# Re-timing side work around TensorE's pauses: layer-norm statistics, low parts on GpSimd, copies on ScalarE, a projection and a q read

## The chip, the cores and the metric

The kernel runs on one core of a Trainium2 chip. The metric is the device time of one execution in microseconds (us), the median of repeated runs. The core has five engines that each work through a queue of their own in program order and wait on semaphores: TensorE (PE, matrix products; PEld is its weight load), VectorE (DVE), ScalarE (ACT), GpSimd (POOL), and SyncE (SP), which issues the DMAs. An engine whose next instruction waits stands still, whatever is ready behind that instruction.

## The reference

A "macaron" block on x of shape (4, 512, 256), float32: half a gated feed-forward network (FFN), attention, and another half FFN, each on a layer norm of x.

```python
x = x + 0.5 * ffn(_layernorm(x))
x = x + attn(_layernorm(x))
x = x + 0.5 * ffn(_layernorm(x))

def ffn(x):      # weights are int32 codes: W = (wq - 128) * scale[:, None]
    return qlinear(silu(qlinear(x, gate)) * qlinear(x, up), down)   # hidden size 704

def attn(x):     # 16 query heads, 4 key/value heads, head size 16, causal
    q, k, v = x @ Wq, x @ Wk, x @ Wv
    q, k = rope(q), rope(k)
    return softmax(mask(q @ k.T / 4)) @ v @ Wproj
```

## The kernel before, in words

Work goes by chunks of 512 tokens, one for each of the four batches. Stage 0 is the first FFN (chunks 0 to 3), then comes attention (batches 0 to 3), then stage 2, the second FFN. Products are done in two or three matmuls on a high part (the value rounded to TensorE's fast float32 form) and a low part (what the rounding left): `xh, xl` for the normalised x, `hh, hl` for the hidden rows, `w3h, w3l` for the q/k/v weights.

**An FFN chunk** is six units i of 128 hidden rows (the last of 64). For each unit TensorE does `gate_up(i)`, ScalarE `silu`, VectorE `hidden` (tile `hf`), ScalarE `high_h` (`hh`), GpSimd `low_h` (`hl`), and TensorE `down(i)`, two units behind. `down(4)` and `down(5)` of a chunk come after the next chunk's `gate_up(0)`; those of chunk 3 come at the end of the stage. VectorE then scales the sum (`add_down`), and GpSimd adds it to x (`add_rows`).

**The layer norm** of a coming chunk is prepared beside it: VectorE `row_stats` (four `bn_stats`, four `bn_aggr`) and `row_sums`, GpSimd `deviation` (mean and 1/sqrt), VectorE `normalize` (four tiles `xn`; `xa`, which is named `ytok` in the profile, for batch 0's attention input), TensorE `transpose_x`, ScalarE `high_x`, VectorE `low_x`. GpSimd's `deviation(n)` waits for the statistics, `normalize(n)` for it.

**Batch 0 of attention** (`first_batch`, `FIRST`) is prepared inside chunks 1 to 3 of stage 0: layer norm, three projections (tile 0 keys and values, tiles 1 and 2 queries), a copy to `q_raw`, a DMA that swaps the halves (`q_swap`), `rope` in three steps, and a split into three bf16 parts: `high_q` (ScalarE), `rest_q` (GpSimd; VectorE in `first_q` for tile 1), `middle_q` (ScalarE), `low_q`. SyncE writes the parts to DRAM (`expand`) and reads them back as `qst` and `kst`.

**Attention** runs in slots of 11 units, written out by hand in `STEPS`; tables such as `HIGH_AT` name the (slot, unit) at which each engine's queue gets a step. In a slot TensorE does scores of one group of four heads (L636, L641), VectorE their maxima (`mneg`, L996). Two slots later TensorE repeats the scores with the maxima as extra rows of `qst` (`shifted`, L665, which alternates between two banks), ScalarE takes the exponential (`exps`, L1259), and a slot later TensorE multiplies by v (L680). The maxima reach `qst` by `copy_max` (ScalarE, `mT`) and `max_rows` on SyncE. The same tables place the preparation of the next batch: its q, k, v and ropes in slots 1 to 3.

A name such as `(2, 1)` in a table is (chunk, unit) in stage 0, and (slot, unit) in attention. `bank` is a PSUM bank; for chunks 1 and 3, `qst` in the profile is also the home of xh and xl.

Of the kernel before, what the change touches and what calls it, by code (L numbers as in the profile page):

```python
# [143 lines left out]
def build(nc, x, wq, wk, wv, wproj, w_gate, s_gate, w_up, s_up, w_down, s_down, rope, out):  # L144
    with ExitStack() as ctx:
# [180 lines left out]
        def _(sp):  # L326
# [65 lines left out]
            for b in range(B):  # L392
                following = b + 1 < B
                if b > 0:
                    read_q(b, 1)
                    max_rows(b - 1, 3)
                if following:
                    swap(b + 1, KV_TILE)
                if b > 0:
                    read_q(b, 2)  # L400
                max_rows(b, 0)
                if following:
                    swap(b + 1, Q_TILE)
                    write(b + 1, KV_TILE)
                if b > 0:
                    read_q(b, 3)
                if following:
                    read_k(b + 1)
                max_rows(b, 1)
                if following:  # L410
                    swap(b + 1, Q_TILE + 1)
                    write(b + 1, Q_TILE)
                max_rows(b, 2)
                if following:
                    read_q(b + 1, 0)
                    write(b + 1, Q_TILE + 1)
# [369 lines left out]
        def _(dve):  # L786
# [101 lines left out]
            def ffn(base, stage):  # L888
# [17 lines left out]
                def first_batch(c, i):  # L906
                    if (c, i) == (1, 2):
                        dve.wait_ge(x_done, PRIMED + X_PER_CHUNK)
                        row_stats(FIRST, 0)
                    if (c, i) == (1, 3):  # L910
                        row_sums(FIRST, 0)
                    if (c, i) == (1, 5):
                        for t in range(NT):
                            normalize_tile(FIRST, 0, t, xa)
                    if (c, i) == (2, 1):
# [5 lines left out]
                    if (c, i) == (3, 3):  # L921
                        row_stats(B + 1, 1)
                        row_sums(B + 1, 1)
                    if (c, i) == (3, 5):
                        normalize(B + 1, 1)

# [6 lines left out]
                def chunk(c, following, first=False):  # L933
                    n = c + base
                    nx = None if following is None else order(stage, c + 1)
                    ahead = (stage == 0 and c == 0) or (stage > 0 and c < B - 2)
                    hidden(n, 0)
                    for p in range(2 if c > 0 else 0):
                        add_down(stage, c - 1, p)
                        if p == 0 and stage == 0 and (c, 0) == FIRST_X_AT:  # L940
                            low_x(FIRST, xah, xal)
                    hidden(n, 1)
                    if first:
# [8 lines left out]
                    if following is not None and not first:  # L952
                        normalize(nx, following)
# [10 lines left out]
                    if following is not None:  # L964
                        low_x(nx, *x_parts(n + 1))
                    if first:
                        row_stats(nx + 1, c + 2)
                    elif ahead:
                        row_sums(nx + 1, c + 2)
# [3 lines left out]
                    if first:  # L973
                        row_sums(nx + 1, c + 2)
                    if stage == 0:
# [11 lines left out]
            def attention():  # L987
# [53 lines left out]
                def iteration(b):  # L1041
                    for slot, i in STEPS:
# [9 lines left out]
                        if present("x", b + 1):  # L1052
                            n, c = b + B + 2, (b + 2) % B
                            if (slot, i) == SUMS_AT:
# [50 lines left out]
        def _(act):  # L1105
# [91 lines left out]
            def ffn(base, stage):  # L1197
                def first_batch(at):
# [5 lines left out]
                    if at == FIRST_V_AT:  # L1204
                        copy_v(0, tr_bank[0])
                    for pos in range(2):
                        if at == FIRST_HIGH_AT[pos]:
                            high_q(0, pos)
                        if at == FIRST_MIDDLE_AT[pos]:
                            middle_q(0, pos)  # L1210
# [27 lines left out]
            def attention():  # L1238
# [52 lines left out]

                high_q(0, 2)
                middle_q(0, 2)
# [42 lines left out]
        def _(pool):  # L1336
# [82 lines left out]
            def ffn(base, stage):  # L1419
# [18 lines left out]

                deviations = {(0, 1): 1, (0, 5): 2, (1, 4): FIRST, (2, 1): B, (3, 4): B + 1} if stage == 0 else {(1, 5): 2 * B + 3}

                def chunk(c):
                    for i in range(HT):
                        low_h(c + base, i)
                        if i == 0 and c > 0:
# [4 lines left out]
                        if (c, i) in deviations:  # L1449
                            deviation(deviations[(c, i)])  # L1450
                        if stage == 0:
                            first_batch((c, i))

                for c in range(1 if stage else 0, B):
                    chunk(c)
                for p in range(1 if stage else 2):
                    add_rows(B - 1, p)

            def attention():
# [49 lines left out]

                rest_q(0, 2)  # L1510
                low_q(0, 2)
                for b in range(B + 1):
# [45 lines left out]
```

## Time and profile before

| | |
|---|---|
| median of 3 runs | 404.87 us (400.84 to 405.74) |
| the profiled execution | 401.78 us |
| its span, first to last instruction | 399.8 us |
| TensorE busy | 349.7 us, 87% of the span |
| VectorE, ScalarE, GpSimd busy | 272.2, 214.2, 233.7 us |
| granted TensorE clock, mean over the span | 0.952 |

The span is 1.98 us shorter than the profiled execution; what lies around it is taken as fixed. The granted clock is 1.00 at 2.4 GHz and 0.50 at 1.2 GHz. Stage 0's chunks 1 to 3 take 43 to 112 us of the span, batch 0 of attention 112 to 160 us, the rest of attention runs to about 327 us, and stage 2 to the end.

### The profile page before, as it was taken

Reading aid. Unit: us, or ns where it says so; the run is one execution under the profiler, and the core shown is the slowest. Engines: PE = TensorE matmul, PEld = TensorE weight load, DVE = VectorE, ACT = ScalarE, POOL = GpSimd, SP = SyncE. Lnnn points to the kernel's source line nnn. Section 1 sums busy time; section 2 is a strip of 40 time slices with the busy share of each in tenths; the row PEclk is TensorE's granted clock in tenths of the full one; section 3 lists DMA queues with packets and bytes.
Section 4 is the critical chain, followed back from the end, with each engine's and each line's share of the span. In section 5 each row is a group of like instructions: output and inputs, shape, how many; then the busy total and the mean of one; then the engine's idle time right before and its main releaser. Section 6 shows DMA issues by size and latency. Waiting matters only on the chain.

```text
span 399.8 us, 6671 instructions
## 1 busy us (share of the span) xinstructions
PE 349.7 (87%) x2375; PEld 240.1 (60%) x2375; DVE 272.2 (68%) x555; ACT 214.2 (54%) x385; POOL 233.7 (58%) x267
## 2 busy tenths in 40 slices
PE   1889898979679685999989999999999899999991
PEld 1778777868556342555455554544555379888881
DVE  4867597865776895669857798588876454676522
ACT  2666443473321384567755676566656773454450
POOL 6125855977761678567784687843312453657652
PEclk9999898998966699899999999999999999999998
DMA  8900000212605342324432254402100000101011
GB/s 266 289 5 1 1 2 0 55 26 79 199 21 163 106 128 79 101 66 148 147 92 71 68 158 137 144 18 47 36 3 3 1 2 0 54 2 52 0 54 56
DMA packets 24322, 28.78 MB, mean 72 GB/s; under 512 B 5088, under 2 KB 20448, under 8 KB 24288
## 3 DMA queue, kind: packets, MB, share of 16 engines
q1 hardware_dynamic: 24288, 28.33, 23.8%
q8 instruction: 21, 0.34, 0.4%
q14 instruction: 13, 0.11, 0.1%
HBM read 13.44 MB, written 11.53 MB: 62 GB/s over the span
## 4 chain that ended last, share of the span: by engine, by line
PE 39%; POOL 18%; DVE 7%; ACT 7%; DMA 6%; issue 5%; SPq 4%; POOLq 0%; DVEq 0%; ACTq 0%
PE bank L436 12%; PE bank L438 8%; PE bank L680 5%; DMA q_swap<-q_raw 5%; PE bank L440 4%; POOL hl L1416 3%; PE bank L665 3%; POOL parts L1398 3%; ACT pT L1259 3%; POOL q_swap L1400 3%; SPq L378 3%; PE bank L636 3%; POOL q_swap L1403 3%; DVE mneg L996 3%; POOL xn L1379 2%
## 5 line engine op out<-in xcount | busy, mean ns | idle before, releaser
L996 DVE TENSOR_REDUCE mneg<-bank 128x1 f32<-128x384 f32 (+3 forms) x176 | 106.7, 636 | 39.4 <-PE bank L641 38.8
L1259 ACT ACTIVATE pT<-bank 128x512 f32<-128x512 f32 x160 | 89.9, 595 | 43.0 <-PE bank L665 42.8
L1416 POOL TENSOR_TENSOR hl<-hf,hh 128x512 fp32r<-128x512 f32 (+1 forms) x48 | 63.1, 1316 | 64.5 <-ACT hh L1195 64.3
L636 PE MATMUL bank<-kst,qst 96*128 96x128 bf16 (+3 forms) x256 | 66.1, 319 | 7.7 <-DMA qst<-expand 3.1
L1467 POOL TENSOR_SCALAR_AFFINE_SELECT pT<-pT 128x512 f32<-128x512 f32 x64 | 39.8, 637 | 54.5 <-ACT pT L1259 54.4
L665 PE MATMUL bank<-qst,kst 99*128 99x512 bf16 (+3 forms) x256 | 61.3, 304 | 6.5 <-ACT pT L1259 4.0
L885 DVE SCALAR_TENSOR_TENSOR hf<-bank,s_gu,sg 128x512 f32<-128x512 f32 (+1 forms) x48 | 35.6, 744 | 37.8 <-ACT sg L1185 24.6
L436 PE MATMUL bank<-dh,hh 128*128 128x256 f32 (+1 forms) x192 | 49.1, 290 | 10.5 <-POOL hl L1416 10.5
L636 PEld LDWEIGHTS bank<-kst,qst 96*128 96x128 bf16 x256 | 23.5, 103 | 50.1 <-DVE mneg L996 25.8
L1195 ACT ACTIVATE hh<-hf 128x512 fp32r<-128x512 f32 (+1 forms) x48 | 30.2, 630 | 37.5 <-DVE hf L885 37.4
L440 PE MATMUL bank<-dh,hl 128*128 128x256 f32 (+1 forms) x192 | 47.3, 281 | 0.0
L680 PE MATMUL bank<-pT,vtok 128*32 128x128 f32 (+3 forms) x512 | 47.1, 444 | 0.0
L436 PEld LDWEIGHTS bank<-dh,hh 128*128 128x128 f32 (+1 forms) x192 | 36.6, 190 | 14.4 <-POOL hl L1416 12.9
L1185 ACT ACTIVATE sg<-bank,s_gu 128x512 f32<-128x512 f32 (+1 forms) x48 | 32.8, 686 | 23.1 <-PE bank L438 21.5
L641 PE MATMUL bank<-causal_b,ident_b 128*128 128x128 bf16 (+2 forms) x176 | 45.1, 256 | 0.0
L440 PEld LDWEIGHTS bank<-dh,hl 128*128 128x128 f32 (+1 forms) x192 | 36.6, 191 | 1.1
L436 PE MATMUL bank<-qst,guh 128*128 128x512 f32 x88 | 36.9, 420 | 0.0
L438 PE MATMUL bank<-qst,guh 128*128 128x512 f32 x88 | 36.4, 414 | 0.0
L436 PE MATMUL bank<-xh,guh 128*128 128x512 f32 x88 | 36.2, 411 | 0.0
L438 PE MATMUL bank<-xl,guh 128*128 128x512 f32 x88 | 34.8, 395 | 0.0
L665 PEld LDWEIGHTS bank<-qst,kst 99*128 99x128 bf16 x256 | 20.0, 98 | 23.4 <-ACT pT L1259 13.2
L820 DVE TENSOR_SCALAR xn<-X,mean,rstd 128x256 f32<-128x256 f32 x32 | 23.0, 780 | 5.4 <-POOL rstd L1371 5.4
(147 smaller groups left out, 605.4 us busy)
## 6 DMA issues: line engine op xcount, KB each, us to landing
qst<-expand SPq DMA_DIRECT2D x16, 384.0 KB, 4.0
expand<-parts SPq DMA_DIRECT2D x12, 384.0 KB, 3.0
q_swap<-q_raw SPq DMA_DIRECT2D x24, 128.0 KB, 2.4
expand<-parts SPq DMA_DIRECT2D x12, 256.0 KB, 3.2
X<-L_attn_x_dram SPq DMA_DIRECT2D x1, 1536.0 KB, 9.5
expand<-parts SPq DMA_DIRECT2D x12, 128.0 KB, 3.5
kst<-expand SPq DMA_DIRECT2D x4, 384.0 KB, 3.6
out_dram<-X SPq DMA_DIRECT2D x3, 512.0 KB, 2.9
```

The source lines that it names most:

```text
L436: pe.matmul(acc, ah, bh, start=start, stop=False, skip_group_check=check)
L438: last = pe.matmul(acc, ah, bl, start=False, stop=(stop and al is None), skip_group_check=check)
L440: last = pe.matmul(acc, al, bh, start=False, stop=stop, skip_group_check=check)
L636: pe.matmul(acc[:, keys * a:keys * a + keys], qst[0:QROWS, 4 * g + h, P * j:P * j + P], kst[0:QROWS, b % 2, g, 0:keys], start=(a == 0), st ...
L641: pe.matmul(diagonal, ident_b[:, :], causal_b[:, 0:n, :], start=False, stop=True, skip_group_check=True).then_inc(s_ready, 1)
L665: last = pe.matmul(p_bank[w % P_BANKS][:, col:col + n], kst[0:QROWS + PARTS, b % 2, g, P * kt:P * kt + P], qst[0:QROWS + PARTS, 4 * g + h, ...
L680: last = pe.matmul(pv_bank[VW * h:VW * h + VW, P * kt:T], vtok[:, kt, g, :], pT[:, g % 2, u, col:col + T - P * kt], start=(kt == 0), stop= ...
L885: dve.scalar_tensor_tensor(hf[0:rows, i % 2, :], gu_bank[u][0:rows, :], s_gu[0:rows, s:s + 1], sg[0:rows, i % 2, :], ALU.mult, ALU.mult).t ...
L996: dve.tensor_reduce(mneg[:, g % 2, heads[0]:heads[-1] + 1, j], acc[:, 0:keys * len(heads)].rearrange("p (a k) -> p a k", k=keys), AX.X, AL ...
L1259: act.activation(pT[:, g % 2, i, :], p_bank[w % P_BANKS][:, :], ACT.Exp, scale=float(HD) ** -0.5).then_inc(exp_done, 1)
L1416: pool.tensor_tensor(hl[0:rows, i, :], hf[0:rows, i % 2, :], hh[0:rows, i, :].bitcast(F32), ALU.subtract).then_inc(hl_done, 1)
L1467: pool.affine_select(out=view, in_=view, compare_op=ALU.is_ge, fill=0.0, base=0, pattern=[[0, count], [1, P]], channel_multiplier=-1).then ...
```

## The change

No instruction is added or removed; the same ones stand elsewhere in the queues of all five engines. The core of the diff:

```diff
-SUMS_AT, STATS_AT, ... = (1, 5), ...
+FIRST_SUMS_AT, SUMS_AT, STATS_AT, ... = (0, 8), (1, 5), ...
-HIGH_AT = [(pos + 1, 4) for pos in range(TILES)]
-REST_AT = [(pos + 1, 5) for pos in range(TILES)]
-MIDDLE_AT = [(pos + 1, 6) for pos in range(TILES)]
-LOW_AT = [(pos + 1, 7) for pos in range(TILES)]
+HIGH_AT = [(pos + 1, 6) for pos in range(TILES)]
+REST_AT = [(pos + 1, 7) for pos in range(TILES)]
+MIDDLE_AT = [(pos + 1, 8) for pos in range(TILES)]
+LOW_AT = [(pos + 1, 9) for pos in range(TILES)]
-FIRST_X_AT = (2, 0)
-FIRST_PROJECT_AT = [(2, 1), (2, 2), (2, 3)]
+FIRST_X_AT = (2, 1)
+FIRST_PROJECT_AT = [(2, 2), (2, 2), (2, 3)]
-FIRST_HIGH_AT = [(2, 4), (3, 0)]
-FIRST_MIDDLE_AT = [(3, 0), (3, 2)]
-FIRST_KV_AT = [(2, 2), (2, 2), (2, 2), (2, 4), (3, 0)]
-FIRST_Q_AT = [(2, 5), (2, 5), (2, 5), (3, 1), (3, 2)]
+FIRST_HIGH_AT = [(2, 5), (2, 4), (3, 4)]
+FIRST_MIDDLE_AT = [(3, 0), (3, 0)]
+FIRST_KV_AT = [(2, 2), (2, 2), (2, 3), (2, 5), (3, 0)]
+FIRST_Q_AT = [(2, 3), (2, 3), (2, 3), (2, 5), (3, 0)]
-PROJECTIONS_POOL_AT = [(1, 1), (1, 2), (1, 5)]
-FIRST_ROPE_AT = [(3, 3), (3, 4), (3, 5)]
+PROJECTIONS_POOL_AT = [(1, 1), (1, 2), (2, 4)]
+FIRST_ROPE_AT = [(3, 1), (3, 2), (3, 2)]
...
                     swap(b + 1, Q_TILE + 1)
                     write(b + 1, Q_TILE)
+                    read_q(b + 1, 0)
                 max_rows(b, 2)
                 if following:
-                    read_q(b + 1, 0)
                     write(b + 1, Q_TILE + 1)
...
-                deviations = {(0, 1): 1, (0, 5): 2, (1, 4): FIRST, (2, 1): B, (3, 4): B + 1} if stage == 0 else ...
+                deviations = {(0, 1): 1, (1, 0): 2, (1, 5): FIRST, (2, 1): B, (3, 2): B + 1} if stage == 0 else ...
...
+                if stage == 0:
+                    rest_q(0, 2)
+                    low_q(0, 2)
                 for p in range(1 if stage else 2):
                     add_rows(B - 1, p)
```

`high_q(0, 2)` on ScalarE moves from the start of attention to (3, 4), and `middle_q(0, 2)` stays there. On GpSimd `deviation` now comes ahead of `add_rows` and the weight split of its unit.

On VectorE, in stage 0: the statistics of chunk 2 move behind unit 5 of chunk 0 and the sums behind unit 0 of chunk 1; chunk 2's `normalize` is cut in two pairs of tiles; the FFN of chunk 2 begins ahead of batch 0's `normalize`. Before (from the last `low_x` of chunk 0 to the end of chunk 1):

```order
L826 TENSOR_TENSOR qst<-bank,qst 128x512 x2
L793 BN_STATS stats<-X 128x6 x4
L800 BN_AGGR mv<-stats 128x2 x4
L885 SCALAR_TENSOR_TENSOR hf<-bank,s_gu,sg 64x512
L806 TENSOR_REDUCE part_sum<-X 128x64
L809 TENSOR_REDUCE row_sum<-part_sum 128x4
L885 SCALAR_TENSOR_TENSOR hf<-bank,s_gu,sg 128x512
L869 TENSOR_TENSOR delta<-bank,sd_half 128x512
L869 TENSOR_TENSOR pT<-bank,sd_half 128x512
L885 SCALAR_TENSOR_TENSOR hf<-bank,s_gu,sg 128x512 x2
L820 TENSOR_SCALAR xn<-X,mean,rstd 128x256 x4
L793 BN_STATS stats<-X 128x6 x4
```

and now:

```order
L826 TENSOR_TENSOR qst<-bank,qst 128x512 x2
L885 SCALAR_TENSOR_TENSOR hf<-bank,s_gu,sg 64x512
L793 BN_STATS stats<-X 128x6 x4
L800 BN_AGGR mv<-stats 128x2 x4
L885 SCALAR_TENSOR_TENSOR hf<-bank,s_gu,sg 128x512
L806 TENSOR_REDUCE part_sum<-X 128x64
L809 TENSOR_REDUCE row_sum<-part_sum 128x4
L869 TENSOR_TENSOR delta<-bank,sd_half 128x512
L869 TENSOR_TENSOR pT<-bank,sd_half 128x512
L885 SCALAR_TENSOR_TENSOR hf<-bank,s_gu,sg 128x512
L820 TENSOR_SCALAR xn<-X,mean,rstd 128x256 x2
L885 SCALAR_TENSOR_TENSOR hf<-bank,s_gu,sg 128x512
```

Each `hf` (`hidden`) now stands ahead of a piece of side work that it stood behind.

On GpSimd, in chunk 3, before (from unit 1's `low_h` to the first steps of attention; L1398, L1400, L1403 are the three steps of `rope`, L1407 `rest_q`, L1411 `low_q`, L1437 `add_rows`):

```order
L1416 TENSOR_TENSOR hl<-hf,hh 128x512 x3
L1398 TENSOR_TENSOR parts<-q_raw,cs 128x512
L1416 TENSOR_TENSOR hl<-hf,hh 128x512
L1368 TENSOR_TENSOR mean<-row_sum,inv_c 128x4
L1369 TENSOR_TENSOR veps<-mv,eps 128x4
L1371 TENSOR_TENSOR rstd<-veps,neg_half 128x4
L1400 TENSOR_TENSOR q_swap<-q_swap,cs 128x512
L1416 TENSOR_TENSOR hl<-hf,hh 64x512
L1403 TENSOR_TENSOR q_swap<-parts,q_swap 128x512
L1437 TENSOR_TENSOR X<-X,delta 128x512
L1437 TENSOR_TENSOR X<-X,pT 128x512
L1407 TENSOR_TENSOR q_swap<-q_swap,parts 128x512
```

and now, with its line numbers 8 higher:

```order
L1406 TENSOR_TENSOR parts<-q_raw,cs 128x512
L1424 TENSOR_TENSOR hl<-hf,hh 128x512
L1376 TENSOR_TENSOR mean<-row_sum,inv_c 128x4
L1377 TENSOR_TENSOR veps<-mv,eps 128x4
L1379 TENSOR_TENSOR rstd<-veps,neg_half 128x4
L1408 TENSOR_TENSOR q_swap<-q_swap,cs 128x512
L1411 TENSOR_TENSOR q_swap<-parts,q_swap 128x512
L1424 TENSOR_TENSOR hl<-hf,hh 128x512 x2
L1424 TENSOR_TENSOR hl<-hf,hh 64x512
L1415 TENSOR_TENSOR q_swap<-q_swap,parts 128x512
L1419 TENSOR_TENSOR parts<-q_swap,parts 128x512
L1445 TENSOR_TENSOR X<-X,delta 128x512
```

The ropes and the deviation now stand ahead of the `low_h` of unit 3, nothing stands between those of units 3, 4 and 5, and tile 2's `rest_q` and `low_q` come ahead of `add_rows`.

On ScalarE, in slot 3 of batch 0, before (L1129 `high_q`, L1133 `middle_q`, L1251 `copy_max`):

```order
L1259 ACTIVATE pT<-bank 128x512 x8
L1129 ACTIVATE parts<-q_swap 128x512
L1259 ACTIVATE pT<-bank 128x512 x2
L1251 ACTIVATE mT<-bank 48x128
L1133 ACTIVATE parts<-q_swap 128x512
```

and now:

```order
L1268 ACTIVATE pT<-bank 128x512 x8
L1260 ACTIVATE mT<-bank 48x128
L1138 ACTIVATE parts<-q_swap 128x512
L1268 ACTIVATE pT<-bank 128x512 x2
L1142 ACTIVATE parts<-q_swap 128x512
```

The exponentials of units 4 and 5 and the copy of the maxima now stand ahead of `high_q`, which waits for the rope.

## Rows read from the trace of the kernel before

**Rows 1.** Waits of TensorE, 40 to 165 us: releaser, us in total, times, longest.

```profile
PE bank L436 <- POOL hl L1416: 9.1, 6, 2.7
PE bank L665 <- ACT pT L1259: 3.2, 3, 1.9
PE bank L636 <- DMA qst<-expand: 3.1, 1, 3.1
PE bank L636 <- DVE xl L1029: 1.9, 1, 1.9
PE bank L665 <- DMA qst<-mT: 1.7, 1, 1.7
PE bank L636 <- DVE mneg L996: 1.6, 2, 1.4
PE bank L436 <- DVE xl L1029: 1.1, 1, 1.1
PE bank L473 <- DVE ytok L820: 1.0, 1, 1.0
```

**Rows 2.** Busy time by stretch: length, PE, PEld, DVE, ACT, POOL, granted clock, DMA.

```profile
44.30:47.70 3.40, 3.40 (x10) 2.62 (x9) 1.29 (x2) 1.45 (x3) 3.10 (x3) 0.51 0.00 0
...
109.10:115.90 6.80, 5.93 (x28) 4.73 (x29) 6.03 (x9) 0.63 (x1) 5.23 (x5) 0.50 0.03 11
...
119.30:126.20 6.90, 6.09 (x22) 4.05 (x23) 3.16 (x7) 1.20 (x2) 0.00 (x0) 0.51 0.75 236
...
163.70:330.00 166.30, 159.37 (x1308) 87.28 (x1307) 123.56 (x279) 109.95 (x210) 93.04 (x124) 1.00 0.24 69
```

**Rows 3.** Groups of instructions, 40 to 160 us: count, busy, mean ns, idle before.

```profile
L885 DVE SCALAR_TENSOR_TENSOR hf<-bank,s_gu,sg 128x512 f32<-128x512 f32 (+1 forms) x19 | 14.1, 742 | 11.6 <-ACT sg L1185 6.4 <-issue 3.5 <-PE bank L438 1.7
L820 DVE TENSOR_SCALAR xn<-X,mean,rstd 128x256 f32<-128x256 f32 x12 | 12.5, 1102 | 2.3 <-POOL rstd L1371 2.3
...
L1416 POOL TENSOR_TENSOR hl<-hf,hh 128x512 fp32r<-128x512 f32 (+1 forms) x19 | 25.5, 1341 | 17.4 <-ACT hh L1195 17.4
```

**Rows 4.** Timeline of VectorE: start, us, instructions, idle before.

```profile
32.80 2.35 DVE L820 TENSOR_SCALAR xn<-X,mean,rstd 128x256 f32<-128x256 f32 x4
...
61.65 3.35 DVE L820 TENSOR_SCALAR ytok<-X,mean,rstd 128x256 f32<-128x256 f32 x4 [1.33 <-POOL rstd L1371]
```

**Rows 5.** Timeline of TensorE, chunks 2 and 3.

```profile
89.90 0.38 PE L436 MATMUL bank<-dh,hh 64*128 64x256 f32 x1 [2.56 <-POOL hl L1416]
...
100.29 0.39 PE L438 MATMUL bank<-qst,guh 128*128 128x512 f32 x1
100.52 0.39 PE L436 MATMUL bank<-qst,guh 128*128 128x512 f32 x1
...
109.97 0.58 PE L436 MATMUL bank<-dh,hh 64*128 64x256 f32 x1 [2.71 <-POOL hl L1416]
```

**Rows 6.** Timelines of GpSimd, ScalarE and VectorE at the start of batch 0.

```profile
85.80 2.37 POOL L1407 TENSOR_TENSOR q_swap<-q_swap,parts 128x512 f32<-128x512 f32 x1
...
116.48 0.63 ACT L1133 ACTIVATE parts<-q_swap 128x512 bf16<-128x512 f32 x1 [4.55 <-POOL q_swap L1407]
...
123.61 1.89 DVE L996 TENSOR_REDUCE mneg<-bank 128x1 f32<-128x512 f32 x3 [3.18 <-PE bank L641]
```

**Rows 7.** Timeline of SyncE's DMA issues.

```profile
95.56 1.57 SPq L359 DMA_DIRECT2D expand<-parts  x3
...
105.34 0.86 SPq L372 DMA_DIRECT2D qst<-expand  x2
...
156.35 0.52 SPq L372 DMA_DIRECT2D qst<-expand  x1
...
195.54 1.97 SPq L359 DMA_DIRECT2D expand<-parts  x3
203.58 1.81 SPq L378 DMA_DIRECT2D qst<-mT  x3
```

**Rows 8.** DMA issues by kind, whole run: count, KB, median us to landing.

```profile
qst<-expand SPq DMA_DIRECT2D x16, 384.0 KB, 4.0
```

More of the change, by code:

```diff
@@ L906, in first_batch @@
                 def first_batch(c, i):
-                    if (c, i) == (1, 2):
+                    if (c, i) == (1, 3):
                         dve.wait_ge(x_done, PRIMED + X_PER_CHUNK)
                         row_stats(FIRST, 0)
-                    if (c, i) == (1, 3):
+                    if (c, i) == (1, 5):
                         row_sums(FIRST, 0)
[L912 to L915, printed above, removed]
+                    if (c, i) == FIRST_X_AT:
+                        low_x(FIRST, xah, xal)
                         row_stats(order(0, B - 1), B - 1)
@@ L920, in first_batch @@
                             first_q(step)
-                    if (c, i) == (3, 3):
+                    if (c, i) == (3, 1):
                         row_stats(B + 1, 1)
+                    if (c, i) == (3, 2):
                         row_sums(B + 1, 1)
-                    if (c, i) == (3, 5):
-                        normalize(B + 1, 1)
+                    if c == 3 and i in (3, 4):
+                        for t in (2 * i - 6, 2 * i - 5):
+                            normalize_tile(B + 1, 1, t)
                 def find_low():
@@ L937, in chunk @@
                     hidden(n, 0)
+                    if stage == 0 and c == 1:
+                        row_sums(nx, following)
+                    if stage == 0 and c == 2:
+                        for t in range(NT):
+                            normalize_tile(FIRST, 0, t, xa)
                     for p in range(2 if c > 0 else 0):
                         add_down(stage, c - 1, p)
-                        if p == 0 and stage == 0 and (c, 0) == FIRST_X_AT:
-                            low_x(FIRST, xah, xal)
+                    if stage == 0:
+                        first_batch(c, 0)
                     hidden(n, 1)
+                    if stage == 0 and c == 1:
+                        for t in range(2):
+                            normalize_tile(nx, following, t)
                     if first:
@@ L951, in chunk @@
                     hidden(n, 2)
-                    if following is not None and not first:
+                    if stage == 0 and c == 1:
+                        for t in range(2, NT):
+                            normalize_tile(nx, following, t)
+                    elif following is not None and not first:
                         normalize(nx, following)
@@ L965, in chunk @@
                         low_x(nx, *x_parts(n + 1))
-                    if first:
-                        row_stats(nx + 1, c + 2)
-                    elif ahead:
+                    if ahead and not first:
                         row_sums(nx + 1, c + 2)
@@ L1053, in iteration @@
                             n, c = b + B + 2, (b + 2) % B
-                            if (slot, i) == SUMS_AT:
+                            if (slot, i) == (SUMS_AT if b > 0 else FIRST_SUMS_AT):
                                 row_sums(n, c)
@@ L1205, in first_batch @@
                         copy_v(0, tr_bank[0])
-                    for pos in range(2):
+                    for pos in range(TILES):
                         if at == FIRST_HIGH_AT[pos]:
                             high_q(0, pos)
-                        if at == FIRST_MIDDLE_AT[pos]:
+                        if pos < 2 and at == FIRST_MIDDLE_AT[pos]:
                             middle_q(0, pos)
@@ L1437, in add_rows @@
                     pool.tensor_tensor(rows, rows, delta[p][:, :, :], ALU.add).then_inc(x_done, 1)
[L1439 removed]
+                deviations = {(0, 1): 1, (1, 0): 2, (1, 5): FIRST, (2, 1): B, (3, 2): B + 1} if stage == 0 else {(1, 5): 2 * B + 3}
                 def chunk(c):
@@ L1443, in chunk @@
                         low_h(c + base, i)
+                        if (c, i) in deviations:
+                            deviation(deviations[(c, i)])
                         if i == 0 and c > 0:
@@ L1455, in ffn @@
                     chunk(c)
+                if stage == 0:
+                    rest_q(0, 2)
+                    low_q(0, 2)
                 for p in range(1 if stage else 2):
```

9 lines of the change are left out of this document (2 added, 7 removed).

## The prediction

> **What bounds the kernel now.** I read the clock and the busy time by stretch first, then TensorE's waits, and only then the timelines of the engines it waits for. From 163.7 to 330 us TensorE is busy 159.4 of 166.3 us at full clock [rows 2]: it is the bound there, and little is to be had. Between 40 and 165 us it is not. There it stands still for 9.1 + 3.2 + 3.1 + 1.9 + 1.7 + 1.6 + 1.1 + 1.0 = 22.7 us in 16 pauses [rows 1], and in seven stretches its clock is at the lower of its two levels: four of 3.4 us and three of 6.8 us, of which three stand in [rows 2]. Each of them starts some us after pauses of 1.4 us or more; pauses of 0.8 us alone were followed by none. In those seven TensorE is busy about 30 us (for instance 3.40, 5.93 and 6.09) at half speed, which costs half of that, 15 us. So 22.7 + 15 = 37.7 us is what a perfect order could give back at most.
>
> Who ends the pauses: in stage 0 nearly always GpSimd's `low_h` (9.1 us in 6 pauses, up to 2.7 [rows 1, 5]); at the start of batch 0 a `low_x` that waits for ScalarE, which itself sits 4.55 us before `middle_q(0, 2)` waiting for GpSimd [rows 6]; then VectorE's maxima, the DMA of the maxima rows, the exponentials (three pauses, 1.9 the longest) and, at the start of batch 1, the read of q, 3.1 us.
>
> **The change, part by part.** Nothing is added, so the cost is in what waits behind what. My unit prices: a 512-column matmul starts 0.23 us after the one before at full clock (100.29 to 100.52, [rows 5]), so a `gate_up` of eight is 1.84 us and a projection of six 1.4; a `hidden` 0.74 busy, some 0.67 in a row; a `low_h` and every other full-width GpSimd operation 1.3 (1.34 with what delays it) [rows 3]; a `normalize` tile 0.6 alone (2.35 for four), 0.84 to 1.1 beside GpSimd [rows 3, 4]. An instruction handed from engine to engine I give 0.05 to 0.1 us. With these I went through the new order from 40 us on. The old pauses all change; the ones I find in their place are these.
>
> Chunk 0 to 1: unit 5's `hf` no longer stands behind the statistics, which frees about 0.5 of 1.4 us; 0.9 is left. In chunk 1 `hf` of unit 3 comes after two tiles instead of after four and the statistics (3 to 4 us earlier). `down(1)` then waits for its `low_h`, since `deviation` and two `add_rows` (1.4 + 2.6) are ahead of it: 0.3.
>
> Chunk 2: batch 0's `normalize` now follows a chain of `low_h` 1.3, `deviation` 1.4 and four tiles 3.3 [rows 4], together 6.0, of which TensorE covers 4.4 with the rest of two `gate_up` and two `down`: a pause of 1.5 ahead of the transposes where 1.0 was. The next: the `low_x` behind `add_down` and `hidden`, 0.6. The moved projection costs TensorE nothing by itself. VectorE is the bound from here to the end of the chunk; at the turn to chunk 3 remain 0.7 (for `low_x`) and 1.0 (for `low_h(5)`, with the moved `wpl` split, 1.3, ahead of it) in place of 2.56 [rows 5].
>
> Chunk 3: GpSimd is the bound. From `low_h(4)` of chunk 2 on it has 18 full-width operations and a deviation before the last `low_h`, 18 x 1.3 + 1.4 = 24.8 us, and now two steps of the rope and the deviation stand ahead of `low_h(3)`. ScalarE at its start waits in `middle_q(0, 0)` for `rest_q`, with `hh(0)` queued behind: 1.8 us in which GpSimd is idle, partly the idle time it must have anyway. TensorE's pauses: 1.9 for `low_h(1)`, 3.1 for `low_h(3)`, 1.6 for `low_h(5)`. That is more than the 0.8 and 2.7 of before. The first scores then wait for q: the write of the key parts went out at 95.56 and the read of q at 105.34, landing 4.0 later [rows 7, 8], 14 us in all; in the new order the last low part of tile 0 is ready about 92 to 93, so q lands at 106 to 107 against an end of chunk 3 near 106: 1.2.
>
> So far 0.9 + 0.3 + 1.5 + 0.6 + 0.7 + 1.0 + 1.9 + 3.1 + 1.6 + 1.2 = 12.8 us of pauses.
>
> Slots 0 and 1 of batch 0: here VectorE is the bound, 7 us of maxima and 0.7 of splitting them for each slot, and a moved row sum of 1.4 us. Since `high_q(0, 2)` is done in chunk 3 and `xn` ready, ScalarE copies xh at once; the 4.55 us wait and the 3.2 us in which VectorE stood before 123.61 [rows 6] go. From the first scores to the first `shifted` I get 17.5 us for 12.0 us of TensorE's work: 5.5 of pauses.
>
> Slots 2 and 3: the exponentials of units 4 and 5 no longer stand behind `high_q`, so the three pauses for them go. The q read went out at 156.35, after `max_rows`; ahead of it, it goes as soon as its write has landed. But `low_q` now stands behind two masks. I get q landed within 1 us of when TensorE comes to batch 1: 0.8 of pause, not 3.1. Later batches gain some 0.7 in small waits that are outside the 22.7 us.
>
> Sum: 12.8 + 5.5 + 0.8 = 19.1 us of pauses against 22.7, which is only 3.6 us less, and 0.7 later; and 15 us if no slow stretch came back: 19.3. But five of my pauses are of 1.5 us or more, some of them in pairs, and the rows show slow stretches behind such ones. I charge four stretches of 3.4 us at half of that, 6.8, and 2 us for operations that delay each other: GpSimd's `rest_q` took 2.37 beside VectorE [rows 6], and two of VectorE's steps now run beside the rope. 19.3 - 6.8 - 2 = 10.5 us. Bounds: clock from none coming back (0) to all (15); the delays from 0 to 5, by 1.1 us more for each of some five pairs.
>
> VectorE's tile takes 0.6 us alone and up to 1.1 beside GpSimd [rows 3, 4]: that is the row. The Trainium skill's page "SBUF — State Buffer" (section "SBUF: two separate sides") says that the two share a port pair under an exclusive lock, where the loser waits for the whole instruction. By it each of the sixteen tiles could cost a whole GpSimd operation, some 0.2 us more than the row, and my sum would be near 394; the row is of the same kind, so by that rule the trace agrees, and I keep the row's price.
>
> **The forecast.** Against the profiled execution's own 401.78 us: 401.8 - 10.5 = 391.3. The median of the runs shown is 3.1 above the profiled one, with runs 5 us apart; I take 391.5 for the median, since fewer slow stretches leave less to vary.
>
> **Rivals.** *The clock holds.* If the pauses of 1.5 to 3.1 us come out shorter, no slow stretch comes back: 401.8 - 19.3 + 2 = 384.5. For it: after 165 us full clock holds through many pauses of 0.2 to 0.5. Against: GpSimd's load in chunk 3.
>
> *The pauses only move.* Chunk 3's pauses are larger, the clock falls behind each of them, and batch 0 starts slow as it does now. Then of 15 us of clock 10 to 12 come back and the rest is the 3.6 less 2: 401.8 - 5 = 397 (395 to 402). For it: GpSimd's queue in chunk 3 is no shorter, and the write and read of q set the start of batch 0. If in addition the write lands late and q's pause at batch 1 stays, it is 400.
>
> *Slower: the maxima rows behind q's read.* SyncE now waits for the landing of `write(b + 1, 1)` with `max_rows(b, 2)` queued behind, and TensorE's `shifted` of that group waits for those rows. In batch 1 the write was out by 197.5 and the maxima rows went at 203.58 [rows 7]; two masks and a later `high_q` move the write by some 1 to 2 us, and its landing I put at about q's 4.0 [rows 8]. So SyncE is free again at about 203, and the DMA of q (4.0 us [rows 8]) runs beside the small ones. It decides from about 4 us of further delay on. At 8 us, three batches would each lose 3.5 us and a slow stretch of 1.7 behind it, 15.6: 401.8 + 15.6 = 417 if stage 0 gives nothing, 407 with the forecast's gain.
>
> **How the numbers follow.** Forecast 0.52, clock holds 0.18, pauses only move 0.27, slower 0.03. The range 384.5 to 399 leaves out half of the first rival's own spread and the end of the second. About 2%, 8 us, is what a measurement of this kernel tells from no change: faster by more needs under 396.8, which the forecast and the first rival meet nearly always, and the second sometimes: 0.74; within 2% 0.23; slower 0.03.
>
> **What would show it.** Right: chunk 1 without a slow stretch; TensorE at batch 0's first scores about 106 to 108 instead of 112; the longest pauses in chunk 3 for `low_h(3)`; no ScalarE wait for GpSimd at batch 0's start; batch 1 begun by about 143 to 149 instead of 160.5, with q's wait under 1 us. Wrong: as many slow stretches between 40 and 165 us as now; pauses for `mT` rows in slots 0 of batches 1 to 3; or a batch 0 that starts no earlier than 110.

## The result, and the profile after

The changed kernel took 395.82 us (median of 10 runs, 394.89 to 399.75), the kernel before 401.47 us on the same chip (10 runs, 399.08 to 407.1). The ratio is 0.9896 [0.9867, 0.9924]: a gain of 1.0%, or 5.65 us by the medians, where 10.5 was forecast. The gain is clear of zero and the time lies in the forecast range, but the forecast was about twice what came. The profiled execution took 398.27 us (span 396.3), against 401.78 (399.8) before.

Waits of TensorE after the change, 40 to 165 us, in the columns of [rows 1]:

```profile
PE bank L436 <- POOL hl L1424: 6.6, 4, 2.9
PE bank L592 <- POOL xn L1387: 5.3, 1, 5.3
PE bank L665 <- DMA qst<-mT: 1.9, 2, 1.3
PE bank L636 <- DVE mneg L1005: 1.7, 3, 1.3
PE bank L665 <- ACT pT L1268: 1.4, 3, 0.7
PE bank L436 <- DVE xl L1038: 0.9, 1, 0.9
PE bank L436 <- DVE qst L826: 0.6, 2, 0.4
PE bank L473 <- DVE ytok L820: 0.5, 1, 0.5
PE bank L636 <- issue: 0.2, 1, 0.2
```

They sum to 19.1 us, exactly the sum of the prediction, and for a different reason. The read of q (3.1 us), `low_x` of batch 0 (1.9) and part of `low_h` are gone. In their place stands one line that the prediction does not have: 5.3 us for `xn`, batch 1's normalized token rows, made by GpSimd.

TensorE's timeline after: the low parts of the hidden vectors at chunks 2 and 3, the first scores of batch 0 and of batch 1, and the transposes of `xn`:

```profile
84.20 0.38 PE L436 MATMUL bank<-dh,hh 64*128 64x256 f32 x1 [1.34 <-POOL hl L1424]
...
101.19 0.38 PE L436 MATMUL bank<-dh,hh 128*128 128x256 f32 x1 [2.92 <-POOL hl L1424]
...
105.53 0.39 PE L436 MATMUL bank<-dh,hh 64*128 64x256 f32 x1 [1.51 <-POOL hl L1424]
...
107.06 0.61 PE L636 MATMUL bank<-kst,qst 96*128 96x128 bf16 x4
...
144.33 0.39 PE L636 MATMUL bank<-kst,qst 96*128 96x128 bf16 x4
...
151.99 1.09 PE L592 MATMUL bank<-ident,xn 128*128 128x128 f32 x4 [5.30 <-POOL xn L1387]
```

Batch 0 is begun at 107.06 and batch 1 at 144.33, with no wait for q. Before, they were at 111.97 and 160.45. So TensorE led by 16.1 us at batch 1's first scores, and 7.7 us later, at the transposes of `xn`, by 12.2 us (164.22 before). That wait alone does not say why it is so long; GpSimd's timeline does:

```profile
142.02 1.16 POOL L1415 TENSOR_TENSOR q_swap<-q_swap,parts 128x512 f32<-128x512 f32 x1 [0.15 <-ACT parts L1138]
143.13 1.23 POOL L1478 TENSOR_SCALAR_AFFINE_SELECT pT<-pT 128x512 f32<-128x512 f32 x2
144.32 1.16 POOL L1419 TENSOR_TENSOR parts<-q_swap,parts 128x512 bf16<-128x512 f32 x1
145.88 1.02 POOL L1379 TENSOR_TENSOR rstd<-veps,neg_half 128x4 f32<-128x4 f32 x1
147.00 4.84 POOL L1387 TENSOR_SCALAR xn<-X,mean,rstd 128x256 f32<-128x256 f32 x4
```

and the same step of the kernel before:

```profile
159.13 4.84 POOL L1379 TENSOR_SCALAR xn<-X,mean,rstd 128x256 f32<-128x256 f32 x4
```

There it ended at 164.0, just before TensorE wanted it at 164.22. The row has no wait because the 3.1 us for q, ahead of it, held TensorE back. Busy time by stretch, after (columns as in [rows 2]), shows that GpSimd works almost without a break from batch 0's slot 1 up to these tiles, and where the slow clock stands:

```profile
40.90:85.60 44.70, 41.42 (x236) 34.99 (x236) 37.48 (x67) 22.53 (x38) 35.26 (x33) 1.00 0.08 19
85.60:89.10 3.50, 3.50 (x10) 2.68 (x10) 1.89 (x4) 2.06 (x4) 2.06 (x2) 0.51 0.00 0
106.10:112.90 6.80, 6.58 (x32) 4.62 (x31) 5.06 (x9) 1.82 (x3) 4.28 (x5) 0.50 0.37 130
...
120.70:152.00 31.30, 22.09 (x164) 11.12 (x165) 25.49 (x56) 19.21 (x36) 28.94 (x32) 0.98 0.44 132
...
150.50:157.30 6.80, 5.31 (x23) 2.59 (x24) 2.30 (x5) 1.69 (x3) 2.77 (x5) 0.50 0.02 5
...
191.50:198.30 6.80, 6.33 (x33) 3.39 (x37) 2.95 (x6) 3.08 (x7) 1.16 (x1) 0.50 0.13 42
```

GpSimd is busy 28.94 of 31.30 us. Chunk 1's slow stretch is gone. Up to 165 us, 3.5 + 6.8 + 6.8 us are at the lower level, with 3.50 + 6.58 + 5.31 = 15.4 us of work in them: 7.7 us lost, where seven stretches lost 15 before. The last row is new: between 165 and 330 us there was none in the trace of before [rows 2].

The waits of TensorE behind 165 us (to 330), which the prediction called 0.7 us of gain. Before:

```profile
PE bank L592 <- DVE ytok L1023: 1.4, 3, 0.5
PE bank L592 <- POOL xn L1379: 1.1, 2, 0.6
```

and after:

```profile
PE bank L592 <- POOL xn L1387: 3.1, 2, 1.6
PE bank L592 <- DVE ytok L1032: 3.0, 3, 1.8
PE bank L636 <- DVE mneg L1005: 2.2, 2, 1.1
```

All waits of this stretch together rose from some 6.4 to 10.7 us, and the new slow stretch costs half of its 6.33, 3.2 us. The lead over the kernel before follows: 12.2 us at batch 1's `xn`, 9.7 at the start of its slot 1 (163.78 against 173.49), 3.5 at the end. So in these two executions nearly two thirds of what the kernel had won by then was given back, nearly all of it in batches 1 and 2. (The profiled execution is 2.5 us above the median of its kernel, so the loss of a usual execution may be smaller; the experiments size it.)

Why the maxima (`mneg`) came late there shows in VectorE's timeline, with GpSimd's rope at 186.41 (1.27 us) and 187.64 (1.28 us) beside it:

```profile
186.47 1.24 DVE L1019 CAST mpart<-m_rest 128x16 bf16<-128x16 f32 x1
187.74 1.20 DVE L1021 TENSOR_TENSOR mpart<-m_rest,mpart 128x16 bf16<-128x16 f32 x1
...
189.60 0.34 PE L636 MATMUL bank<-kst,qst 96*128 96x384 bf16 x1 [1.10 <-DVE mneg L1005]
191.97 1.09 PE L592 MATMUL bank<-ident,ytok 128*128 128x128 f32 x4 [1.76 <-DVE ytok L1032]
```

Two operations on 16 columns, which take 0.17 us elsewhere, took 1.24 and 1.20 us: as long as the GpSimd operations beside them. TensorE, at the end of that queue, then paused for 1.10 and for 1.76 us, and its clock fell.

Where the clock falls changes from execution to execution. A second profile of the very same kernel (395.10 us) has the same pause of 1.34 us at the end of chunk 2 and no slow stretch behind it, and behind 165 us it lost 1.7 us to the clock where this one lost 3.2.

### The profile page after: what moved, and what is told of

It is laid out like the page before. It is cut to its first block, busy times and chain, and to the rows that moved or that the text cites. A ratio compares the mean times of both kernels' runs of the same rounds, so it can differ in the third digit from the quotient of the medians.

```text
span 396.3 us, 6656 instructions
## 1 busy us (share of the span) xinstructions
PE 343.4 (87%) x2360; PEld 234.8 (59%) x2375; DVE 275.6 (70%) x555; ACT 215.4 (54%) x385; POOL 232.5 (59%) x267
## 4 chain that ended last, share of the span: by engine, by line
PE 44%; POOL 14%; DVE 13%; issue 6%; ACT 3%; DMA 1%; SPq 1%; POOLq 0%; DVEq 0%; ACTq 0%
PE bank L436 9%; PE bank L680 8%; PE bank L438 6%; PE bank L636 6%; PE bank L665 5%; DVE mneg L1005 5%; PE bank L440 4%; POOL hl L1424 3%; POOL xn L1387 3%; PE bank L592 3%; PE bank L641 1%; POOL parts L1419 1%; POOL rstd L1379 1%; DVE xn L820 1%; ACT pT L1268 1%
## 5 line engine op out<-in xcount | busy, mean ns | idle before, releaser
L636 PE MATMUL bank<-kst,qst 96*128 96x128 bf16 (+3 forms) x256 | 64.9, 313 | 4.7 <-DVE mneg L1005 3.9
L680 PE MATMUL bank<-pT,vtok 128*32 128x128 f32 (+3 forms) x512 | 48.7, 457 | 0.0
L436 PEld LDWEIGHTS bank<-dh,hh 128*128 128x128 f32 (+1 forms) x192 | 36.2, 189 | 12.2 <-POOL hl L1424 10.4
L641 PE MATMUL bank<-causal_b,ident_b 128*128 128x128 bf16 (+1 forms) x161 | 38.4, 239 | 0.0
L436 PE MATMUL bank<-qst,guh 128*128 128x512 f32 x88 | 36.1, 410 | 0.4 <-DVE qst L826 0.4
L438 PE MATMUL bank<-qst,guh 128*128 128x512 f32 x88 | 35.5, 403 | 0.0
L665 PEld LDWEIGHTS bank<-qst,kst 99*128 99x128 bf16 x256 | 21.0, 100 | 18.5 <-ACT pT L1268 6.9
```

Of the source, the lines that this page charges most:

```text
L436: pe.matmul(acc, ah, bh, start=start, stop=False, skip_group_check=check)
L438: last = pe.matmul(acc, ah, bl, start=False, stop=(stop and al is None), skip_group_check=check)
L636: pe.matmul(acc[:, keys * a:keys * a + keys], qst[0:QROWS, 4 * g + h, P * j:P * j + P], kst[0:QROWS, b % 2, g, 0:keys], start=(a == 0), st ...
L641: pe.matmul(diagonal, ident_b[:, :], causal_b[:, 0:n, :], start=False, stop=True, skip_group_check=True).then_inc(s_ready, 1)
L665: last = pe.matmul(p_bank[w % P_BANKS][:, col:col + n], kst[0:QROWS + PARTS, b % 2, g, P * kt:P * kt + P], qst[0:QROWS + PARTS, 4 * g + h, ...
L680: last = pe.matmul(pv_bank[VW * h:VW * h + VW, P * kt:T], vtok[:, kt, g, :], pT[:, g % 2, u, col:col + T - P * kt], start=(kt == 0), stop= ...
```

## The experiments

The kernels were measured in three sessions; those of one session shared a chip and the runs of the kernel before: the first four (before 401.80 us, 13 runs), the next four (401.02, 7 runs) and the last four (401.51, 11 runs). Each time is a median, each ratio that to the kernel before.

**The change again, and its two parts.** The change falls into stage 0 (statistics, deviations, first projection) and attention (`HIGH_AT` to `LOW_AT` two units later, the q read ahead of the maxima rows, the earlier row sums).

> The changed kernel once more, as the measure for the three run beside it. Both theories: about 4 to 6 us under the kernel before, with TensorE waiting about 5 us at the start of batch 1 for GpSimd's xn.

Measured: 395.38 us, 0.9838 [0.9767, 0.9909]. TensorE's timeline of this second profile of the changed kernel, at the turn to chunk 3 and at `low_h(1)` of chunk 3:

```profile
84.42 0.38 PE L436 MATMUL bank<-dh,hh 64*128 64x256 f32 x1 [1.34 <-POOL hl L1424]
...
93.61 0.38 PE L436 MATMUL bank<-dh,hh 128*128 128x256 f32 x1 [1.31 <-POOL hl L1424]
```

From 85 to 90 us its granted clock was 1.00; in the first profile it was 0.51 from 85.6 to 89.1, and the second of these pauses was missing.

```diff
# stage 0's part alone: the attention part is undone
-HIGH_AT = [(pos + 1, 6) for pos in range(TILES)]
+HIGH_AT = [(pos + 1, 4) for pos in range(TILES)]
 ... (REST_AT to 5, MIDDLE_AT to 6, LOW_AT to 7 likewise)
-                    read_q(b + 1, 0)
                 max_rows(b, 2)
                 if following:
+                    read_q(b + 1, 0)
-                            if (slot, i) == (SUMS_AT if b > 0 else FIRST_SUMS_AT):
+                            if (slot, i) == SUMS_AT:
```

> The stage 0 part alone: the tables of attention (the shift of high_q to low_q by two units), the order of read_q and max_rows and the place of batch 0's row sums are those of before. Theory A (what is won ahead of batch 1 is covered there by GpSimd's queue, which sets when batch 1's xn is ready): batch 0 starts 5 us sooner as in the changed kernel, q's pause at batch 1 comes back (about 3 us) and hides the normalize, so the whole is only 2 to 4 us under before. Theory B (the loss is in the later batches, by the shift): here the later batches keep their old waits, the gain of stage 0 goes through to the end, and the time is 6 us or more under before, faster than the changed kernel.

Measured: 395.99 us, 0.9837 [0.9767, 0.9907], 5.8 us under the kernel before, which lies between the ranges of the two theories. The other half, the same attention edits made to the kernel before:

> The attention part alone, stage 0 as before. Theory A: slots 2 and 3 of batch 0 gain some 4 us, and TensorE then waits 3 to 5 us for xn at batch 1, so within 2 us of before. Theory B: in addition about 1 us is lost in each of batches 1 to 3, so 0 to 3 us over before.

Measured: 401.40 us, 0.9967 [0.9923, 1.0011]. Stage 0's part alone gives a gain that can't be told from the whole one, and the attention part nothing that can be told from zero. Yet it moved its pauses, as TensorE's timeline of that kernel shows:

```profile
160.15 1.08 PE L592 MATMUL bank<-ident,xn 128*128 128x128 f32 x4 [5.24 <-POOL xn L1379]
...
196.92 0.34 PE L636 MATMUL bank<-kst,qst 96*128 96x384 bf16 x1 [1.10 <-DVE mneg L996]
199.28 0.63 PE L592 MATMUL bank<-ident,ytok 128*128 128x128 f32 x4 [1.75 <-DVE ytok L1023]
212.38 0.63 PE L592 MATMUL bank<-ident,xn 128*128 128x128 f32 x4 [1.45 <-POOL xn L1379]
```

With stage 0 as before, the same four waits are there with nearly the same lengths (5.30, 1.10, 1.76 and 1.65 in the change). They belong to the attention part, not to the two parts together. The slow stretch does not: this execution had the 1.10 and 1.75 us pauses and none behind 165 us. In the stage 0 kernel the `xn` wait at batch 1 was 0.22 us, behind a 1.86 us wait for q. It had a slow stretch of 3.4 us from 199.5 us, behind a pause of 1.87 us for an exponential, though nothing is shifted there.

**The shift in batch 0 only.** It keeps everything, but lets `HIGH_AT` to `LOW_AT` move by two units only while batch 1 is prepared.

```diff
+FIRST_SHIFT = 2
+def shifted_by(b, places):
+    return [(slot, i + (FIRST_SHIFT if b == 0 else 0)) for slot, i in places]
-                            if (slot, i) in HIGH_AT:
-                                high_q(b + 1, HIGH_AT.index((slot, i)))
+                            if (slot, i) in shifted_by(b, HIGH_AT):
+                                high_q(b + 1, slot - 1)
 ... (HIGH_AT to LOW_AT back to units 4 to 7; middle_q, rest_q and low_q likewise)
```

> The changed kernel with the two-unit shift of high_q, rest_q, middle_q and low_q in batch 0 alone; batches 1 and 2 have the old places. Theory A: the 5 us wait at batch 1 stays, and the time is within 1 us of the changed kernel. Theory B (the shift holds up rest_q, low_q and so normalize in batches 1 and 2, and the ropes meet VectorE's small operations): the waits of 1.65 and 1.49 us for xn at batches 2 and 3 fall to about 0.6, and those of 1.1 and 1.8 us near 190 us go, so 3 to 5 us under the changed kernel.

Measured: 393.37 us, 0.9802 [0.9723, 0.988]. TensorE's waits from 165 to 330 us fell back to those of the kernel before:

```profile
PE bank L599 <- DVE ytok L1039: 1.4, 3, 0.5
PE bank L599 <- POOL xn L1394: 1.1, 2, 0.6
```

No wait for `mneg` is left there. Against the change in the same session it is 2.0 us by the medians, less than the 3 to 5 of theory B, and the two intervals overlap: that these waits go is shown by the trace, what they are worth is not settled. Run again in the second session:

> The kernel with the shift in batch 0 alone once more, as the measure for the three beside it: 393 us, with a 5.4 us wait for xn at batch 1.

Measured: 392.71 us, 0.9781 [0.9735, 0.9827]. The wait for `xn` was 5.32 us. This execution also had a pause of 1.90 us for an exponential in batch 2 (243.77), and a slow stretch of 3.4 us behind it. So the old places are not free in the later batches either; in some executions the shift does have a pause to remove there.

**Contention by itself.** The change as it is, but GpSimd's rope of each tile waits until VectorE has split that slot's maxima, so that the two cannot meet.

```diff
-                    if nb > 0 and pos == KV_TILE:
-                        pool.wait_ge(ml_done, PRIMED + KV * (nb - 1) + 1)
+                    if nb > 0:
+                        pool.wait_ge(ml_done, PRIMED + KV * (nb - 1) + pos + 1)
```

> The changed kernel with one wait added: from batch 1's slots on, each tile's rope on GpSimd waits until VectorE has split the maxima of that slot, as the rope of tile 0 already does. If the 1.1 and 1.8 us waits near 190 us (and 1.1 and 0.65 near 231) come from VectorE's small operations standing still while GpSimd's rope holds what both share, the 1.2 us operations of the split fall to 0.2 to 0.3 us and those waits go, while the waits for xn at batches 2 and 3 grow by up to 1 us: 0 to 3 us under the changed kernel. If they come from the place of high_q on ScalarE, nothing changes.

Measured: 392.02 us, 0.9755 [0.9705, 0.9806]. VectorE's timeline at the same place, and TensorE's wait behind it:

```profile
187.59 0.17 DVE L1019 CAST mpart<-m_rest 128x16 bf16<-128x16 f32 x1
187.80 0.17 DVE L1021 TENSOR_TENSOR mpart<-m_rest,mpart 128x16 bf16<-128x16 f32 x1
...
191.00 0.63 PE L592 MATMUL bank<-ident,ytok 128*128 128x128 f32 x4 [0.83 <-DVE ytok L1032]
```

1.24 and 1.20 us became 0.17 and 0.17; both waits for `mneg` went and 1.76 became 0.83. (The kernel with the attention part alone has the same 1.24 and 1.20 us, at 193.78 and 195.06.) The wait only delays GpSimd, and the kernel is as fast as the one without the later shifts (392.71 in the same session). Its waits for `xn` stayed (5.03, 1.47, 1.47). That the collision makes the waits for `mneg` is shown; that it is the larger part of the loss in batches 1 and 2 is likely, but the interval overlaps that of the change in the first session (0.9838 [0.9767, 0.9909]), and the change was not run in this one.

**Is `xn` what is late at batch 1?** On top of the shift in batch 0 only: GpSimd computes that deviation at (3, 3) and VectorE normalizes two of the four tiles.

```diff
+FIRST_DEVIATION_AT, FIRST_NORMALIZE_AT = (3, 3), {(3, 6): 0, (3, 8): 1}
+                            if b == 0 and (slot, i) in FIRST_NORMALIZE_AT:
+                                normalize_tile(n, c, FIRST_NORMALIZE_AT[slot, i])
 ...
-            def normalize(n, c, before):
+            def normalize(n, c, before, first=0):
-                for t in range(NT):
+                for t in range(first, NT):
 ...
+                        if (slot, i) == (DEVIATION_AT if b > 0 else FIRST_DEVIATION_AT) and present("x", b + 1):
+                            deviation(b + B + 2)
 ... (normalize starts at tile 2 in batch 0)
```

> As the one before, but in batch 0 GpSimd's deviation for batch 1's xn comes right behind tile 2's rope, VectorE normalizes two of the four tiles (behind units 6 and 8 of slot 3) and GpSimd the other two. Theory A (the 5.4 us wait is GpSimd's saturated queue and nothing else): VectorE pays about 1.5 us, xn is ready 2.5 to 3.5 us sooner, the wait falls to 1 to 3 us, the slow stretch behind it may go, and the time is 2 to 5 us lower, 388 to 391 us. Rival (TensorE would wait for something else at that place, the maxima rows or ScalarE behind middle_q): under 1 us.

Measured: 388.82 us, 0.9667 [0.9609, 0.9726], against 0.9781 [0.9735, 0.9827] without it in the same session: 3.9 us, and the intervals are apart. TensorE's, VectorE's and GpSimd's timelines:

```profile
149.95 0.63 PE L600 MATMUL bank<-ident,xn 128*128 128x128 f32 x4 [1.70 <-DVE mneg L1013]
...
143.31 0.72 DVE L828 TENSOR_SCALAR xn<-X,mean,rstd 128x256 f32<-128x256 f32 x1 [0.82 <-POOL rstd L1389]
...
147.38 2.43 POOL L1397 TENSOR_SCALAR xn<-X,mean,rstd 128x256 f32<-128x256 f32 x2
```

The wait fell from 5.4 to 1.70 us. It is put down to `mneg`, but those maxima were done and split by 148.2, and GpSimd's two tiles ended at 149.8, 0.14 before the transposes: it is still `xn`. In the third session:

> The kernel with the divided normalize once more, as the measure for the three beside it and for a closer interval: 387 to 390 us, 3 to 3.7% under the kernel before.

Measured: 389.60 us, 0.9695 [0.9644, 0.9746].

**What the earlier q read is worth while `xn` is late.** The shift in batch 0 only, with `read_q` back behind `max_rows`.

```diff
-                    read_q(b + 1, 0)
                 max_rows(b, 2)
                 if following:
+                    read_q(b + 1, 0)
```

> The kernel with the shift in batch 0 alone, but the read of q behind the maxima rows again, as before. If normalize sets when batch 1 can go on (theory A), q's read 2 to 3 us later falls into the 5.4 us wait and costs under 1 us: same as the kernel with the early read. If q's read was worth its 3.1 us pause, 2 to 4 us slower.

Measured: 391.84 us, 0.9776 [0.9733, 0.9819]: the same as 392.71. TensorE's timeline has the two waits in a row:

```profile
147.30 0.46 PE L643 MATMUL bank<-kst,qst 96*128 96x128 bf16 x4 [2.06 <-DMA qst<-expand]
...
153.06 0.63 PE L599 MATMUL bank<-ident,xn 128*128 128x128 f32 x4 [1.74 <-POOL xn L1394]
```

2.06 + 1.74 against one wait of 5.4 and 5.3 in the two profiles with the early read: the transposes stood at 153.06 here and at 152.63 and 153.18 there. The move of the read is hidden altogether behind `xn`.

**The two parts once more, with both losses mended.** First the kernel before, with its old stage 0, and the mended attention part (shift in batch 0 only, split normalization, early read).

> The attention part alone, stage 0 as before, with the shift in batch 0 alone and the divided normalize. The attention part alone as changed was worth 0.4 us. If what it lacked was only GpSimd's queue and the later batches' waits, it is now worth 5 to 8 us: 393 to 396 us. If the gain hangs on an early start of batch 0, it stays within 3 us of before.

Measured: 394.06 us, 0.9791 [0.974, 0.9843], 7.4 us under the kernel before, where the attention part as changed gave 0.4. Then the best version with no shift at all:

```diff
-FIRST_SHIFT = 2
+FIRST_SHIFT = 0
```

> The kernel with the divided normalize without any shift of high_q to low_q, in batch 0 either. If the shift in batch 0 is what frees the exponentials of units 4 and 5, their waits of 0.4 to 1.9 us and the late copy of the maxima come back: 2 to 5 us slower than with the shift. If GpSimd's queue alone sets the pace there: the same time.

Measured: 394.13 us, 0.9815 [0.9768, 0.9863], against 389.60 with the shift in the same session; the intervals are apart. Three pauses that are absent or shorter with the shift stand in TensorE's timeline:

```profile
129.39 0.53 PE L673 MATMUL bank<-qst,kst 99*128 99x512 bf16 x1 [3.18 <-DMA qst<-mT]
...
147.09 0.39 PE L673 MATMUL bank<-qst,kst 99*128 99x384 bf16 x2 [1.85 <-ACT pT L1278]
150.27 0.61 PE L673 MATMUL bank<-qst,kst 99*128 99x256 bf16 x2 [1.34 <-ACT pT L1278]
```

The longest is for the maxima rows (0.58 with the shift): ScalarE copied the maxima at 126.00, behind `high_q`, which had waited for the rope; with the shift it copied them at 122.01. So in batch 0 the shift is worth 4.5 us. Part of it is what the prediction reasoned, exponentials that no longer stand behind `high_q`; the earlier copy of the maxima, which its sum does not have, is another.

**Chunk 3's longest pause.** In the kernel with the divided normalization, the third step of the rope of batch 0's tile 2 goes behind one more low part.

```diff
-FIRST_ROPE_AT = [(3, 1), (3, 2), (3, 2)]
+FIRST_ROPE_AT = [(3, 1), (3, 2), (3, 3)]
```

> As that one, but the third step of tile 2's rope in chunk 3 stands behind low_h(3) instead of ahead of it. If GpSimd's order is what makes the 2.9 us pause there, the pause falls by 1.3 us to about 1.6 and the end of the chunk moves by 0 to 1 us, since low_h(5) comes no sooner in a full queue: 0 to 2 us lower, with the slow stretch behind it perhaps gone. The rival, that ScalarE's high_q(0, 2) then waits 1.3 us and holds up hh(4): no gain or up to 1 us slower.

Measured: 387.54 us, 0.9693 [0.9629, 0.9758]; the kernel it is compared with had 0.9695 in the same session. The timelines of TensorE, ScalarE and GpSimd:

```profile
100.05 0.38 PE L444 MATMUL bank<-dh,hh 128*128 128x256 f32 x1 [1.51 <-POOL hl L1434]
...
103.87 0.38 PE L444 MATMUL bank<-dh,hh 128*128 128x256 f32 x1 [2.19 <-POOL hl L1434]
...
106.02 0.58 PE L444 MATMUL bank<-dh,hh 64*128 64x256 f32 x1 [0.95 <-POOL hl L1434]
...
101.33 0.63 ACT L1148 ACTIVATE parts<-q_swap 128x512 bf16<-128x512 f32 x1 [4.85 <-POOL q_swap L1421]
...
102.55 1.27 POOL L1434 TENSOR_TENSOR hl<-hf,hh 128x512 fp32r<-128x512 f32 x1 [1.26 <-ACT hh L1214]
```

The pause of 2.90 us became 1.51 and 2.19, and the chunk ended at about the same time (106.02, against 106.23 before that edit). The rival of the expectation is what stopped it: ScalarE's `high_q(0, 2)` got its rope 1.4 us later (101.33 instead of 99.96) with `hh(4)` queued behind it, and GpSimd stood idle for 1.26 us ahead of `low_h(4)`. So GpSimd's queue alone is not the bound there; the wait was handed on through ScalarE. This kernel and the one it starts from are the best versions: ratios of 0.9667 to 0.9695 to the kernel before, where the change has 0.9838 and 0.9896 in other sessions.

## Why the prediction was right in part and wrong in size

**Stage 0 and the first scores: right in the signs, too large in the pauses.** The first scores at 107.06 lie in the 106 to 108 forecast, the longest pause is that for `low_h(3)` (2.92, forecast 3.1), chunk 1 has no slow stretch, and ScalarE's wait of 4.55 us [rows 6] is gone; one of 2.49 us for GpSimd stands at 106.63 in its place. The pauses to that point are 7.7 us (0.87, 0.49, 0.20, 0.38, 1.34, 2.92 and 1.51); 12.8 was forecast. What the sum had too much of: `low_h(1)` in chunk 3 (1.9) and the wait of the first scores for q (1.2), neither of which is there, and 1.4 us in the first two pauses of chunk 2. The first of these is a matter of the clock: in the second profile, where the clock stayed up at 85.6 us, `low_h(1)` made a pause of 1.31 us. That the first scores met their forecast is luck in part. The trace of before has 10.0 us of pauses up to there, so 12.8 would have put them 2.8 us later, and all the slow stretches up to there hold 3.40 + 3.05 + 3.40 + 2.00 us of work and cost half of that, 5.9: 111.97 + 2.8 - 5.9 = 108.9 at the earliest. The stage 0 part alone gave 1.6% and carries the result.

**Slots 0 and 1 and the clock: about right.** 3.4 us of pauses for 5.5; 7.7 us lost to the slow clock for 6.8 charged. At 165 us the kernel led by about 9.7 us, where the forecast, without its later 0.7, is 9.8. That agreement is partly luck: pauses 5.1 us too large in stage 0 made up for the next point. One premise on the clock was also misread: the stretch from 64.7 us in the trace of before followed pauses of 0.82 and 0.74 us, with one of 0.96 under way, and not one of 1.4 or more.

**"0.8 of pause" in slots 2 and 3: wrong.** They hold 2.7 us (1.4 of it still for exponentials, whose pauses I had put at nothing, and 1.3 for the maxima rows), and then 5.3 for `xn`: 8.0 us for 0.8. The q wait did go: SyncE issued the read at 140.22 instead of 156.35 [rows 7], about as much sooner as batch 1 began. The step failed because I asked when q lands and not what else batch 1 needs right behind its first scores. `xn` was ready 0.2 us before its use only because TensorE had waited for q, and the trace of before had that row. The divided normalization with its earlier deviation (3.9 us), the late read (no loss) and the attention part with and without the mend (7.4 against 0.4) show it.

**"Later batches gain some 0.7": wrong in sign.** In the profiled executions they lost 6.2 us (lead from 9.7 to 3.5): 4.3 more us of pauses and 3.2 of a new slow stretch, less what small differences give back. I had applied batch 0's reasoning to all batches. Behind 165 us the kernel before waited 0.7 us in all for exponentials, so in that execution the shift had next to nothing to remove there, while it delayed GpSimd, whose rope then fell on VectorE's split of the maxima. (Two other executions without the shift in these batches had one exponential pause of 1.9 us each.) Taking the shift away there, or only keeping the collision away, took these waits out of the trace. With the 0.7 replaced by -6.2, the sum of the prediction is 10.5 - 6.9 = 3.6, against 3.5 of the profiled execution; that holds because the errors of stage 0 and of slots 2 and 3 cancel. By medians the kernel gained 5.65 us, taking away the shift in the later batches brought 2.0 more and mending `xn` 3.9, so of the two wrong steps the one in slots 2 and 3 is the larger.

**Delays between engines: mechanism known, place missed.** I priced them at up to 1.1 us for each of five pairs, for full tiles in stage 0 only. The Trainium skill's page "SBUF — State Buffer" (section "SBUF: two separate sides") says that, of a GpSimd operation and a VectorE one that needs the pair of ports they share, the one that comes second waits for the whole instruction. The trace agrees with it in the 0.17 us operations: they grew to 1.24 and 1.20 beside GpSimd operations of 1.27 and 1.28, and shrank to 0.17 when kept apart. The price of a collision was the neighbour's length, not a share of one's own. I had weighed that rule for the `normalize` tiles alone and kept the row's smaller price, since there the two differ by 0.2 us a tile; for a 16-column operation they differ by 1 us.

**The rivals.** "The pauses only move" (397) came nearest in time, but not by its mechanism: it had chunk 3 and the clock up to batch 0 spoil the gain, and both were better than that. The pause moved in another place, from q to `xn`. "The clock holds" (384.5) did not come true; the best version comes nearest to it (387.5) with both losses mended. "Slower by the maxima rows" did not appear: the waits for `mT` were 0.3 us behind 165 in the profiled run, 1.3 in another. The 396.8 us that a gain of 2% was to need was taken from the three runs of before (404.87); from the ten runs' 401.47 it is 393.4.

**What stays open.** How the loss in batches 1 and 2 divides between `xn` (3.1 us of waits, 1.1 before), the collisions and the clock is not settled: a kernel with the old places and the collision-free rope was not run, and single executions of one kernel differ by some us in what the clock takes. Why the same pause is followed by a slow stretch in one execution and not in another is open too.

## What to carry to other kernels

Before a wait is taken away, look along every queue for what becomes ready during it: the row without a wait just behind the old pause (here `xn`, done 0.2 us before its use) is the next bound. A shift that is right for the batch whose pause it removes is not free in the batches that have little of that pause; test it by giving each batch its own table. And look at what a delayed GpSimd operation will newly stand beside on VectorE, small operations included.

## What the runs showed of the hardware

A 128x16 operation of VectorE took 0.17 us alone and up to 1.24 beside a GpSimd operation of 1.27: a sevenfold price that a mean over the group hides (11 casts of that kind had a median of 174 ns and a longest of 1,236; kept apart, 12 had 174 and 176). The granted clock fell behind a single pause of 1.34 us (84.20, then 0.51 from 85.60 to 89.10) and behind the pair of 1.10 and 1.76 us at 190. It did not have to: in the second profile of the same kernel it stayed at 1.00 from 85 to 90 us behind the same 1.34, and with the attention part alone it stayed up behind 1.10 and 1.75 us. Normalizing one tile took 1.2 us on GpSimd (4.84 for four) and 0.6 to 0.7 on VectorE, so to hand two of four over costs VectorE less than GpSimd wins.
